# Two row stores held behind the first maxima, and a finer order of TensorE's work in three places of a two-layer transformer kernel

## The chip, the cores and the metric

The kernel runs on the 8 cores of one Trainium2 chip, with no traffic between the cores. The metric is the device time of the slowest core in microseconds (us). Each core has five engines with an instruction stream each: TensorE (PE, matrix products; its weight loads are shown apart as PEld), VectorE (DVE), ScalarE (ACT), GpSimd (POOL) and SyncE (SP), whose stream issues most of the DMAs. The engines wait for each other by semaphores. PSUM, the accumulator memory, has 8 banks of 128 partitions by 512 floats.

## The reference

The input is four sequences of 1024 tokens of width 256. With `LN` a layer norm over the 256 columns, four blocks follow each other:

```
x = x + LN(A0(LN(x)))    A0: 16 heads of 16; softmax(q k^T / 4) v, all 1024 keys; times Wout; plus its own input
x = x + LN(F0(LN(x)))    F0: 10 gate logits, softmax, best two; of these the ones under 8 are renormalised,
                             and 8 experts (256 x 256, with bias) are summed with these weights
x = x + LN(A1(LN(x)))    A1: 16 query heads of 16, one shared key and value head of 16
x = x + LN(F1(LN(x)))    F1: fft, times a sparse complex matrix, ifft, real part; plus a bias
```

Everything is float32. The kernel works with products whose operands are split in a high and a low part.

## The kernel before, in words

Core c works on sequence c // 2. It computes blocks 0 and 1 for all 1024 tokens (the 512 of its own half of the last two blocks come first), and the last two blocks for its own 512 queries.

**Attention (class `Attention`, one object for each layer).** The work goes in *periods* r. In the first layer a period is one half: one group of four heads and 512 queries (8 halves); in the second it is 128 queries of all heads (4 halves). A period has 8 steps s, one for each block of 128 keys. In a step TensorE makes four *scores* matmuls (line 966, transposed scores, one for each head of the group), ScalarE takes their exponential (line 894, 128x512 each), and TensorE multiplies the exponentials of the step before with the values (`weigh`, line 938). The softmax's maxima come from separate products, *items*: two in each step (line 916, two matmuls each), of which VectorE takes the maximum over 1024 keys (line 854, `minus_max`). Items run ahead: step s works on those of half r+1 (s < 5) or r+2 (s >= 5). When the 16 maxima of a half are there, VectorE transposes them (line 859), GpSimd splits them (lines 840, 842), one DMA stores them to DRAM (line 812) and four DMAs load them as two more rows of the query stack (line 823); the first scores matmul of the next half waits for these. For the very first half GpSimd issues both (`by_pool`), for later ones SyncE does. Before period 0 there are two periods with items only (r = -2 from s = 5, and r = -1); `place` numbers their 11 steps 0 to 10. In the last steps of a layer (r = 6 from s = 5, and r = 7, in the first layer) there are no items left: 11 *item-free* steps.

**Row stores.** In the first layer, eight *pieces* of q and k rows (128 rows by 512 tokens, high and low part, two DMAs of 256 KB each for pieces 3 to 5) go from `staging` to DRAM (`Stacks.store`, line 287) and come back in another arrangement as `q_stack` and `k_stack` (lines 302, 311). SyncE issues pieces 0 to 3, the stack loads of half 1 between them, then in r = -1 pieces 4 and 5 (`sync_stored`), then the loads of half 2, each when what it needs has landed. The maxima's path through DRAM uses the same 16 DMA engines.

**Hooks.** After each attention step `hooks.tensor` puts other work into TensorE's stream: in r = 6 and 7 of the first layer the beginning of the experts' stage (`Experts.tensor_early`): `turn_z` (four transposes of the attention's result, line 1228), `product_u` (four matmuls 128x256 with Wout, line 1243), `turn_x` (four transposes, line 1228) and `gates` (line 1257). In the second layer (`Spectral.tensor`) it puts there, by place, the queries (`SecondProjection.queries`, line 1683), the values (line 1710), the folding of the fft into one matrix (`Fold.step`, line 672, 24 matmuls 128x256) and filler matmuls that nothing reads (`keep_warm`, lines 1828 and 1980).

**Experts' stage (class `Experts`).** Tokens go in four pairs of 128-token tiles, two pairs ahead for `turn_z`, `product_u`. A pair takes four *sets* of two experts; a set is two tiles of 6 matmuls 128x512 (lines 1287 to 1289), and VectorE adds it in four instructions (line 1564) scaled by the gate's weights. The gate path of a pair is: `gates` on TensorE, `gate_logits` (VectorE), one exponential (ScalarE, line 1419), `gate_weights` (VectorE, to line 1539), `turn_weights` (TensorE, line 1265), a copy (ScalarE, line 1433), `biases` (TensorE, line 1273).

**Second layer's head (class `SecondProjection`).** The two chunks of 512 tokens are normalised, turned (line 1803), copied and multiplied: keys (line 1811), queries, values. Chunk 0 is ready before the last experts are; chunk 1 needs the last pair.

Every engine's stream is written out in the order of the code; no planner reorders it.

## Time and profile before

| | |
|---|---|
| median of 3 runs | 466.63 us (466.34 to 466.64) |
| profiled execution, its own time | 466.0 us |
| its span on the slowest core (core 2) | 464.1 us |
| spans of the 8 cores | 457.6 to 464.1 us |
| busy share: PE, DVE, ACT, POOL | 90%, 73%, 56%, 19% |
| mean granted clock of core 2 | 0.963 |
| chain that ended last: PE, DVE, ACT, DMA, issue | 65%, 14%, 10%, 4%, 3% |

The span runs from the first to the last instruction of the slowest core; the time of the execution is 1.9 us longer. Busy time of PE is modelled and contains waits between pipelined matmuls, so that 90% is not 90% of what it could do. The granted clock is a share of TensorE's full 2.4 GHz; it has two levels, 1.0 and 0.5, and 0.5 is 1.2 GHz.

### The profile page before, as it was taken

The page shows a single profiled execution, that of the slowest core. Times are in us where ns is not written, and L with a number is a line of the kernel's source. Part 1 is how long each engine was busy: PE and PEld are TensorE (multiplying, and loading weights), DVE is VectorE, ACT ScalarE, POOL GpSimd, SP SyncE. Part 2 cuts the span into 40 slices and gives each one's busy share as a digit, 9 for nine tenths or more (in the row PEclk, how much of TensorE's full clock was granted, in tenths as well). Part 3 has the DMA queues.
Part 4 walks back from the last instruction along what each step waited for, and adds up shares of the span by engine and source line. Part 5 has one row for each costly group of instructions (what it writes and reads, how often), then busy time and mean ns, then how long its engine had stood idle before and what let it go on. Part 6 is the DMA issues. An engine that isn't in the chain of part 4 may idle for free.

```text
span 464.1 us, 6196 instructions; the slowest of 8 cores (457.6 to 464.1 us)
## 1 busy us (share of the span) xinstructions
PE 418.0 (90%) x2246; PEld 214.6 (46%) x2246; DVE 340.2 (73%) x553; ACT 258.4 (56%) x499; POOL 87.3 (19%) x153
## 2 busy tenths in 40 slices
PE   7799869999999999999999898989999999999992
PEld 3575633333333333334437776765367433333341
DVE  5578657888989898985454876875976898994343
ACT  2634247778787777776762253043211677777850
POOL 6324320000313040400220333122100000101111
PEclk9889879999999999999999998999989999999996
DMA  6105461624140101030002000000000000000000
GB/s 169 40 25 138 102 138 25 114 84 127 29 116 5 48 6 45 12 108 6 0 1 79 1 1 0 1 1 1 3 0 6 0 6 0 6 0 7 11 24 11
DMA packets 16530, 17.36 MB, mean 37 GB/s; under 512 B 5930, under 2 KB 12644, under 8 KB 16500
## 3 DMA queue, kind: packets, MB, share of 16 engines
q1 hardware_dynamic: 16116, 16.84, 13.8%
q8 instruction: 18, 0.29, 0.3%
q14 instruction: 12, 0.10, 0.1%
q10 hardware_dynamic: 224, 0.07, 0.1%
q0 software_dynamic: 160, 0.05, 0.0%
HBM read 12.48 MB, written 4.33 MB: 36 GB/s over the span
## 4 chain that ended last, share of the span: by engine, by line
PE 65%; DVE 14%; ACT 10%; DMA 4%; issue 3%; POOL 2%; SPq 0%; ACTq 0%; POOLq 0%; DVEq 0%
PE psum L938 19%; PE psum L966 17%; ACT scratch L894 9%; DVE minus_max L854 6%; PE psum L916 4%; PE psum L586 3%; PE psum L672 3%; PE psum L1287 3%; PE psum L1683 2%; PE psum L1288 2%; PE psum L1289 2%; PE psum L1243 2%; DMA max_parts<-max_parts 2%; DMA x_res<-in_x 1%; PE psum L929 1%
## 5 line engine op out<-in xcount | busy, mean ns | idle before, releaser
L854 DVE TENSOR_REDUCE minus_max<-psum 128x1 f32<-128x1024 f32 x192 | 225.7, 1218 | 42.3 <-PE psum L916 41.8
L894 ACT ACTIVATE scratch<-psum 128x512 f32<-128x512 f32 x384 | 199.3, 608 | 66.3 <-PE psum L966 66.1
L938 PE MATMUL psum<-scratch,v_blocks 128*32 128x512 f32 x768 | 104.0, 614 | 2.7 <-ACT scratch L904 1.1
L966 PE MATMUL psum<-q_stack,k_stack 50*128 50x512 f32 x256 | 90.6, 457 | 14.9 <-ACT scratch L894 9.9
L916 PE MATMUL psum<-k_stack,q_stack 48*128 48x512 f32 x256 | 92.8, 466 | 4.0 <-DMA q_stack<-q_rows 1.9
L966 PEld LDWEIGHTS psum<-q_stack,k_stack 50*128 50x128 f32 x256 | 40.9, 188 | 83.0 <-ACT scratch L894 63.4
L966 PE MATMUL psum<-k_stack 50*128 50x512 f32 x128 | 42.9, 452 | 4.4 <-ACT scratch L894 3.1
L916 PEld LDWEIGHTS psum<-k_stack,q_stack 48*128 48x128 f32 x256 | 40.0, 188 | 10.1 <-DVE minus_max L854 3.8
L916 PE MATMUL psum<-k_stack 48*128 48x512 f32 x128 | 42.7, 455 | 0.2 <-DVE minus_max L854 0.2
L840 POOL TENSOR_TENSOR max_parts<-turned,zeros 128x32 fp32r<-128x32 f32 x12 | 3.0, 250 | 180.7 <-DVE turned L859 180.7
L966 PEld LDWEIGHTS psum<-k_stack 50*128 50x128 f32 x128 | 19.0, 184 | 35.3 <-ACT scratch L894 28.2
L1564 DVE SCALAR_TENSOR_TENSOR scratch<-psum,nb_t,scratch 128x256 f32<-128x256 f32 x64 | 27.0, 476 | 10.6 <-issue 5.0
L938 PEld LDWEIGHTS psum<-scratch,v_blocks 128*32 128x32 f32 x768 | 15.5, 108 | 29.3 <-ACT scratch L894 18.6
L1287 PE MATMUL psum<-staging,q_stack 128*128 128x512 f32 x64 | 27.1, 423 | 0.0
L1288 PE MATMUL psum<-staging,q_stack 128*128 128x512 f32 x64 | 25.7, 401 | 0.0
L1289 PE MATMUL psum<-staging,q_stack 128*128 128x512 f32 x64 | 25.7, 401 | 0.0
L99 ACT ACTIVATE expert_raw<-psum,row_signs_sb 112x512 fp32r<-112x512 f32 x16 | 10.9, 685 | 24.6 <-PE psum L1683 12.1
L916 PEld LDWEIGHTS psum<-k_stack 48*128 48x128 f32 x128 | 18.9, 184 | 8.6 <-DVE minus_max L854 6.0
L1912 POOL TENSOR_TENSOR spec_var<-spec_mv,eps_col 128x1 f32<-128x1 f32 x12 | 2.3, 189 | 69.9 <-DVE spec_mv L1997 69.9
L1683 PE MATMUL psum<-scratch 128*112 128x512 f32 x32 | 15.3, 607 | 0.0
L1287 PEld LDWEIGHTS psum<-staging,q_stack 128*128 128x128 f32 x64 | 12.7, 198 | 4.7 <-issue 2.3
L1289 PEld LDWEIGHTS psum<-staging,q_stack 128*128 128x128 f32 x64 | 12.4, 194 | 2.9
(190 smaller groups left out, 443.6 us busy)
## 6 DMA issues: line engine op xcount, KB each, us to landing
expert_raw<-in_expert_w SPq DMA_DIRECT2D x8, 256.0 KB, 3.0
q_stack<-q_rows SPq DMA_DIRECT2D x14, 128.0 KB, 3.6
k_stack<-k_rows SPq DMA_DIRECT2D x6, 256.0 KB, 4.5
q_rows<-staging SPq DMA_DIRECT2D x6, 256.0 KB
x_res<-in_x SPq DMA_DIRECT2D x4, 256.0 KB, 4.3
k_rows<-staging SPq DMA_DIRECT2D x4, 256.0 KB
q_stack<-q_rows SPq DMA_DIRECT2D x14, 64.0 KB, 3.2
scratch<-in_wq SPq DMA_DIRECT2D x1, 896.0 KB, 4.6
```

Source lines behind the costliest of these rows:

```text
L586: ins = pe.matmul(dst, left(a, k), right(b, k), start=(k == 0 and i == 0), stop=(k == KC - 1 and i == 2))
L672: ins = pe.matmul(m.psum[:, bank, j * D:(j + 1) * D], left[:, kc, j * P:(j + 1) * P], right[:, kc, :], start=(i == 0 and kc == 0), stop=(i ...
L854: dve.tensor_reduce(m.minus_max[:, par, unit:unit + 1], m.psum[:, bank:bank + 2, :], AX.XY, ALU.max, negate=True).then_inc(self.item_done, 1)
L894: act.activation(self.probs[s % self.P_SLOTS][:, h, :], m.psum[:, self.st_bank(r, i)[0], :], ACT.Exp, scale=SCALE).then_inc(self.exp_done, 1)
L916: ins = pe.matmul(m.psum[:, self.S_BANK + 2 * slot + kh, :], self.queries(rows, half, pair, slice(t * P, (t + 1) * P)), self.keys(rows, ha ...
L938: ins = pe.matmul(m.psum[h * VW:(h + 1) * VW, self.PV_BANK, :], self.values(r, s, h), self.probs[s % self.P_SLOTS][:, h, :], start=(s == 0 ...
L966: pe.matmul(m.psum[:, bank, :], self.keys(rows, r, h // 2, slice(s * P, (s + 1) * P)), self.queries(rows, r, h // 2, slice(0, HQ)), start= ...
L1287: pe.matmul(dst, self.x_high[par][:, k, t, :], high, start=(k == 0), stop=False)
L1288: pe.matmul(dst, self.x_high[par][:, k, t, :], low, start=False, stop=False)
L1289: ins = pe.matmul(dst, self.x_low[par][:, k, t, :], high, start=False, stop=(k == KC - 1))
L1564: dve.scalar_tensor_tensor(out=self.y[par][:, t, :], in0=m.psum[:, self.E_BANK + 2 * (s % 2) + t, half * D:(half + 1) * D], scalar=self.we ...
L1683: ins = pe.matmul(self.m.psum[StackRows.ROWS, self.Q_BANK + n % 2, :], self.m.wq1[:, k, HPS * i + pair, :], self.m.xt1[0][:, k, :], start= ...
```

## The change

The numbers in `ge(...)` and `wait_ge(...)` are semaphore counts. Five things change.

1. **Hold.** SyncE issues piece 4 only when the store of the first maxima has landed (`first_stored`), and piece 5 only when all four loads of these maxima have (`first_loaded`).
2. **Quarters.** In item-free steps of the first layer the early work of the experts' stage is called after each of the four scores matmuls (`tensor_quarter`) instead of once behind `weigh`; a `product_u` is spread over two steps, one matmul at a time, and `gates` over two quarters of a step. The second `turn_z` moves from step (6, 7) to (7, 0).
3. **Experts' stage.** TensorE: `turn_weights` goes behind the first tile of set 0; `product_u` goes ahead of `biases`; `turn_x` goes ahead of `product_u` in pair 0 and behind set 1 in the others; the second layer's first `turn` goes ahead of the last set. ScalarE: the copy of the turned weights comes right behind the exponential, `u_norm` ahead of it. VectorE: `split_low` and `gate_logits` each one set of additions later. GpSimd: the second layer's `take_rstd` ahead of one addition.
4. **Second layer's head.** Three queries, not two, come before the second chunk's turn (and four, not three, before the first item); `keep_warm` behind the turn goes; VectorE and ScalarE take rows while GpSimd computes the second chunk's scale, before they normalise.
5. **Places.** The values move from place 5 to 4, the fold from places 6 to 9 to places 5 to 8 and 10, and 3 filler matmuls stand there instead of 7. Waits for bank 6 and for the values move accordingly.

```diff
     def sync_stored(self, sp, attention, r):
         if r == -1:
+            sp.wait_ge(attention.first_stored, 16)
             self.projection.store_piece(sp, 4)
+            sp.wait_ge(attention.first_loaded, attention.MAX_LOADS)
             self.projection.store_piece(sp, 5)
...
                         if units:
                             unit_half(r, *units[side], half, kh)
+                        elif self.layer == 0:
+                            self.hooks.tensor_quarter(pe, self, r, s, 2 * side + kh)
...
+    TURN_Z, PRODUCT, TURN_X, GATES = 0, (1, 3), 4, 6
...
-        for p in self.periods():
-            now, first = self.has(p), p == 0
+        for p in range(self.PAIRS):
+            first, ahead = p == 0, self.has(p + 2)
             if first:
                 self.biases(pe, p)
                 self.experts(pe, p, 1)
                 pe.wait_ge(attention.out_done, attention.halves)
-            if self.has(p + 2):
+            if ahead:
                 self.turn_z(pe, p + 2)
-            if now and not first:
+            if first:
+                self.turn_x(pe, p + 1)
+                self.product_u(pe, p + 2)
+            else:
+                self.experts(pe, p, 0, (0,))
                 self.turn_weights(pe, p)
-                self.experts(pe, p, 0)
+                self.experts(pe, p, 0, (1,))
+                if ahead:
+                    self.product_u(pe, p + 2)
                 self.biases(pe, p)
-            if self.has(p + 2):
-                self.product_u(pe, p + 2)
-            if self.has(p + 1):
-                self.turn_x(pe, p + 1)
-            if now:
-                self.experts(pe, p, 2 if first else 1)
+                self.experts(pe, p, 1)
+                if self.has(p + 1):
+                    self.turn_x(pe, p + 1)
+            self.experts(pe, p, 2)
             if self.has(p + 1):
                 self.gates(pe, p + 1)
-            if now:
-                for s in range(3 if first else 2, self.SETS):
-                    self.experts(pe, p, s)
-            if p == self.PAIRS - 1:
+            else:
                 pe.wait_ge(self.u_ready, self.PAIRS)
                 follow.turn(pe, 0)
-                pe.wait_ge(self.wt_ready, self.PAIRS)
-                follow.keys(pe, 0)
+            self.experts(pe, p, 3)
+        pe.wait_ge(self.wt_ready, self.PAIRS)
+        follow.keys(pe, 0)
...
-    FIRST_UNITS = 3
+    FIRST_UNITS = 4
...
     def wait_values(self, pe):
-        pe.wait_ge(self.v_copied, CHUNKS)
+        pe.wait_ge(self.fold.copied, 3)
...
         self.values(pe, 0, range(CHUNK))
+        self.queries(pe, 2)
         pe.wait_ge(self.experts.added, 4 * Experts.SETS * Experts.PAIRS)
         self.turn(pe, 1)
-        self.keep_warm(pe)
         self.keys(pe, 1)
-        self.queries(pe, 2)
+        self.queries(pe, 3)
...
-    VALUES_AT = {5: 1}
+    VALUES_AT = {4: 1}
-    WARM_AT, WARM_BANK, WARM_LAST = {8: 1, 9: 2, 10: 4}, 7, 5
-    FOLD_AT = {6: range(0, 6), 7: range(6, 12), 8: range(12, 16), 9: range(16, 24)}
+    WARM_AT, WARM_BANK, WARM_LAST = {9: 1, 10: 2}, 7, 5
+    FOLD_AT = {5: range(0, 3), 6: range(3, 6), 7: range(6, 10), 8: range(10, 16), 10: range(16, 24)}
```

What SyncE's stream holds in the second half of r = -1: the two row stores, then the loads of half 2. Before:

```order
L287 DMA q_rows<-staging 8x16x512 [waits qk_low]
L287 DMA q_rows<-staging 8x16x512
L287 DMA k_rows<-staging 8x16x512 [waits qk_low]
L287 DMA k_rows<-staging 8x16x512
L311 DMA k_stack<-k_rows 32x2x1024 [waits k_stored_11,k_stored_10]
```

After:

```order
L287 DMA q_rows<-staging 8x16x512 [waits qk_low,first_stored_0]
L287 DMA q_rows<-staging 8x16x512
L287 DMA k_rows<-staging 8x16x512 [waits qk_low,first_loaded_0]
L287 DMA k_rows<-staging 8x16x512
L311 DMA k_stack<-k_rows 32x2x1024 [waits k_stored_11,k_stored_10]
```

Nothing moved in the stream; two instructions got a second wait, and all behind them wait with them.

TensorE's stream in the first item-free steps, from the first `turn_z` (line 1228 before, 1236 after) on; line 966 is the scores, 938 the product with the values, 1243 (1252 after) `product_u`. Before:

```order
L1228 MATMUL psum<-ident,z_res 128x128 x4
L966 MATMUL psum<-q_stack,k_stack 128x512 x4
L938 MATMUL psum<-scratch,v_blocks 32x512 x4
L1243 MATMUL psum<-wout,v_blocks 128x256 x4
L966 MATMUL psum<-q_stack,k_stack 128x512 x4
L938 MATMUL psum<-scratch,v_blocks 32x512 x4
L1228 MATMUL psum<-ident,z_res 128x128 x4
```

After:

```order
L1236 MATMUL psum<-ident,z_res 128x128 x4
L966 MATMUL psum<-q_stack,k_stack 128x512 x2
L938 MATMUL psum<-scratch,v_blocks 32x512 x4
L966 MATMUL psum<-q_stack,k_stack 128x512
L1252 MATMUL psum<-wout,v_blocks 128x256
L966 MATMUL psum<-q_stack,k_stack 128x512 x2
L1252 MATMUL psum<-wout,v_blocks 128x256
L966 MATMUL psum<-q_stack,k_stack 128x512
L938 MATMUL psum<-scratch,v_blocks 32x512 x4
L966 MATMUL psum<-q_stack,k_stack 128x512
L1252 MATMUL psum<-wout,v_blocks 128x256
```

The transposes now stand between the scores of their step, and the four matmuls of `product_u` between the scores of two steps, two in each.

TensorE's stream where pair 1 of the experts begins; line 1265 (1277 after) is `turn_weights`, 1287 to 1289 (1299 to 1301 after) are the experts' products. Before:

```order
L1289 MATMUL psum<-staging,q_stack 128x512
L1228 MATMUL psum<-ident,z_res 128x128 x4
L1265 MATMUL psum<-ident,nb_t 8x128 x2
L1287 MATMUL psum<-staging,q_stack 128x512
L1288 MATMUL psum<-staging,q_stack 128x512
```

After:

```order
L1236 MATMUL psum<-ident,z_res 128x128 x4
L1299 MATMUL psum<-staging,q_stack 128x512
L1300 MATMUL psum<-staging,q_stack 128x512
L1301 MATMUL psum<-staging,q_stack 128x512
L1299 MATMUL psum<-staging,q_stack 128x512
L1300 MATMUL psum<-staging,q_stack 128x512
L1301 MATMUL psum<-staging,q_stack 128x512
L1277 MATMUL psum<-ident,nb_t 8x128 x2
L1299 MATMUL psum<-staging,q_stack 128x512
```

One tile of six products now stands between the transposes of `turn_z` and those of the gate's weights.

## Rows read from the trace of the kernel before

**Rows 1.** The cores: span, mean granted clock of TensorE.

```profile
core 2: 464.1 us, clock 0.963
core 7: 463.5 us, clock 0.958
```

**Rows 2.** Timeline of core 2, 46 to 64 us: start, duration, engine, line [idle before].

```profile
46.51 4.71 SPq L287 DMA_DIRECT2D k_rows<-staging  x2
51.26 3.29 SPq L287 DMA_DIRECT2D q_rows<-staging  x2
54.60 2.57 SPq L287 DMA_DIRECT2D k_rows<-staging  x2
57.09 2.18 POOL L823 DMA_DIRECT2D q_stack<-max_parts  x4 [5.23 <-DMA max_parts<-max_parts]
63.37 1.72 SPq L311 DMA_DIRECT2D k_stack<-k_rows  x4
63.89 0.54 PE L966 MATMUL psum<-q_stack,k_stack 50*128 50x512 f32 x1 [3.46 <-DMA q_stack<-max_parts]
```

**Rows 3.** Chain of waits of core 2, 45 to 72 us: start, duration, what.

```profile
49.76 7.04 DMA max_parts<-max_parts
58.71 5.14 DMA q_stack<-max_parts
```

**Rows 4.** Stretches, cores 2, 7, 2, 2: window, length, busy time of each engine, PEclk, DMA.

```profile
66.00:68.00 2.00, 2.00 (x8) 1.32 (x7) 1.82 (x3) 1.74 (x5) 0.00 (x0) 0.50 1.02 168
...
62.00:86.00 24.00, 23.69 (x94) 8.29 (x92) 14.62 (x13) 12.77 (x25) 0.50 (x2) 0.51 0.32 51
...
286.00:288.00 2.00, 1.75 (x7) 1.58 (x8) 1.66 (x4) 0.73 (x3) 0.00 (x0) 0.52 0.00 0
...
344.00:346.00 2.00, 2.00 (x7) 1.62 (x6) 1.54 (x2) 0.00 (x0) 0.00 (x0) 0.53 0.00 0
```

**Rows 5.** Chain of waits of core 2: the first `weigh` groups of the first layer.

```profile
68.56 1.86 PE psum L938 x8
...
72.34 0.99 PE psum L938 x8
...
77.85 1.00 PE psum L938 x8
...
80.51 0.99 PE psum L938 x8
```

**Rows 6.** Timeline of core 2, item-free steps, and last their window.

```profile
216.10 1.99 PE L1243 MATMUL psum<-wout,v_blocks 128*128 128x256 f32 x8
...
218.62 2.07 ACT L894 ACTIVATE scratch<-psum 128x512 f32<-128x512 f32 x4 [1.76 <-PE psum L966]
...
222.17 1.31 PE L966 MATMUL psum<-q_stack,k_stack 50*128 50x512 f32 x4
...
226.97 0.73 PE L966 MATMUL psum<-q_stack,k_stack 50*128 50x512 f32 x4
...
241.77 1.94 PE L938 MATMUL psum<-scratch,v_blocks 128*32 128x512 f32 x8 [0.98 <-ACT scratch L894]
...
211.96:241.77 29.81, 28.27 (x173) 12.20 (x173) 13.96 (x46) 22.95 (x46) 5.85 (x11) 1.00 0.01 3
```

**Rows 7.** Timeline of core 2, experts' stage, and first its window.

```profile
245.00:310.30 65.30, 60.75 (x280) 47.70 (x279) 45.93 (x162) 19.53 (x41) 16.57 (x37) 0.97 0.04 15
...
264.00 0.38 PE L1265 MATMUL psum<-ident,nb_t 128*8 128x128 f32 x2 [1.48 <-DVE nb_t L1539]
...
310.15 1.03 PE L1803 MATMUL psum<-ident,z_res 128*128 128x128 f32 x8
```

**Rows 8.** Timeline of core 2, second layer's head, and first its window.

```profile
310.30:362.20 51.90, 50.19 (x197) 29.75 (x194) 37.99 (x50) 11.39 (x19) 4.91 (x12) 0.97 0.01 2
...
324.91 0.74 PE L916 MATMUL psum<-k_stack 48*128 48x512 f32 x4
...
360.28 2.00 PE L1980 MATMUL psum<-x_res,ident 128*128 128x256 f32 x8
...
362.20 0.50 PE L966 MATMUL psum<-k_stack 50*128 50x512 f32 x1
```

More of the change, by code:

```diff
@@ L1250, in turn_x, with gates @@
         self.turn(pe, self.XT_BANK, self.xln[pair % 2]).then_inc(self.xt_full, 1)
[L1252 to L1255 removed]
+    def gates(self, pe, pair, tiles=(0, 1)):
+        if tiles[0] == 0:
+            pe.wait_ge(self.xt_ready, pair + 1)
+            ge(pe, self.wt_ready, pair)
+        for t in tiles:
             for k in range(KC):
```

108 lines of the change are left out of this document (60 added, 48 removed).

## The prediction

> **What bounds the kernel now.** I read the cores first: eight spans from 457.6 to 464.1 us, each core with work of its own, and core 2 the last [rows 1]. Then its chain of waits: 65% of it is TensorE. So the question at each place is where TensorE stands still, or runs at half its clock, and whether the change removes that. Four places answer to it.
>
> First, the start of the first attention. GpSimd's store of the first maxima is issued at 49.76 and takes 7.04 us to land; its loads are issued from 57.09 on, the last lands 5.14 us after its issue, at 63.85 [rows 2, 3]. TensorE had nothing more to do from 63.89 - 3.46 = 60.43 on [rows 2]. Around the two transfers SyncE has row stores in flight: piece 3 from 46.51, piece 4 from 51.26, piece 5 from 54.60 [rows 2]. Piece 5 has landed at 63.37, half a microsecond ahead of the maxima: both end together, on core 2.
>
> Second, the clock. Behind that gap the granted clock is 0.50, the lower level of 1.2 GHz; on core 7 it stays there for nearly 24 us [rows 4]. What it costs is read from the distance of `weigh` groups: 68.56 to 72.34 is 3.78 us for a step, against 2.66 for 77.85 to 80.51 [rows 5]. With the lead before the first group (63.89 to 68.56, 4.67 us, against some 3.5 at full clock) and 0.2 in the next step, about 2.3 us are lost over the 7 us at 0.50 on core 2, 0.33 us for each microsecond. Core 7 lost about 8 by this price, which is why it ends as late as core 2 although it is no later at the start.
>
> Third, the item-free steps. ScalarE needs 2.07 us for a step's four exponentials, but is idle for 1.76 when TensorE puts the whole `product_u` of 1.99 us behind a step, and the step that holds the second one takes 226.97 - 222.17 = 4.80 us [rows 6].
>
> Fourth, the experts' stage and the second layer's head: TensorE is idle for 65.30 - 60.75 = 4.55 us in the one and 51.90 - 50.19 = 1.71 in the other, and each has a stretch at half clock that starts near 286 and 344 us [rows 4, 7, 8].
>
> **The change part by part**, on core 2, against the profiled execution: 466.0 us, a span of 464.1 and 1.9 around it.
>
> *Hold.* The added waits stand ahead of two stores, and SyncE's loads of half 2 are queued behind them. When does the maxima's store land? Not before 50.5, the end of its issue; not later than now, 56.80. What stays ahead of it is piece 3, whose issue ends at 51.22. Piece 5 landed 6.2 us after the end of its issue (54.60 + 2.57) with the rest of piece 4 ahead; half of that for piece 3 alone gives 54. From there to the last load it is 7.05 us now (56.80 to 63.85), with two pieces in flight; 2.5 would be the issue alone (57.09 + 2.18 from 56.80 on). With one piece of the two in flight I take 5.5: 59.5, between 53 and 63.9. That is before 60.43, where TensorE's own work ends and which nothing in the change moves. So the start comes 63.89 - 60.43 = 3.4 us sooner (0 to 3.4), and with the gap the half clock goes: 2.3 more (0 to 2.3).
>
> The Trainium skill, in "DMA: Bandwidth & Descriptors", section "Queues, rings and completion order", has a rule on either side. Each DMA engine takes packets from its queues in turn, so that GpSimd's small store passes SyncE's large ones by itself: then the hold frees next to nothing, and the time is that of the first rival. But a semaphore's increment is written only after every earlier write of that engine, across its queues: then the small transfer is counted as landed only with the large ones, which would agree with 63.37 beside 63.85 [rows 2, 3].
>
> What is late next? Piece 5 is issued at about 59.5 instead of 54.60, so that the loads of half 2 are issued at about 65.5 instead of 63.37. Their first reader is the item of step 5: 60.4 + 5 x 2.66 = 73.7. The four loads of each stack take 3.6 us to issue, to 69.1; 4.6 us are left. Counted as nothing; if the DMA engines, fully busy at 66 to 68 us [rows 4], need more, TensorE waits a microsecond or two there.
>
> *Quarters.* A step with nothing extra is bound by ScalarE, 2.07 us; TensorE needs about 0.67 for the scores and 0.99 for `weigh` [rows 5, 6]. With four transposes or the out item (half of the 1.03 of eight, and start-up [rows 7]: 0.6) TensorE needs 2.26; with half of a product (0.97) 2.64; with the gates about 2.66. Of the 11 steps four carry half a product, four a turn, one the gates, two nothing; the last ends 0.6 later. The sum is 4 x 2.64 + 4 x 2.26 + 2.66 + 2 x 2.07 + 0.6 = 27.0 us against 241.77 - 211.96 = 29.8: 2.8 us gained. Bounds: TensorE's busy time of 28.27 holds waits, and if all of it were work only 1.5 would be left; if interleaving costs a weight load at each switch, less, down to 0; and no more than 29.8 - 11 x 2.07 = 7.
>
> *Experts' stage.* What can go is the idle 4.55 us, of which 1.48 are the wait for the gate's weights alone [rows 7], and the half clock's 3.4 us, worth 1.7: 6.25. `turn_weights` now has a tile of 1.4 us ahead of it, and VectorE makes the weights before, not behind, a set of additions. What is late next is pair 3's `product_u`: it now stands directly behind set 0, but ScalarE copies its input only behind `x1_norm`, which waits for VectorE's and GpSimd's statistics. By the durations of the rows this leaves a gap of 1.6 us. Net 4.6 (0 to 6.3).
>
> *Second layer's head.* Five filler matmuls fewer, four of which take 2.00 us [rows 8]: 2.4. The wait of 1.2 us behind the first turn is now covered by the last set. The stretch at half clock is worth 1.7. Against it: 0.8 where the filler behind the second turn stood, and VectorE. With a query and two items in a step TensorE has 2.6 us of work and VectorE 2.9, so moving the fold ahead pays only where VectorE keeps pace: 1 us off. Net 3.5 (0 to 6). The rows to compare are 310.15, 324.91 and 362.20 [rows 7, 8].
>
> The sum is 3.4 + 2.3 + 2.8 + 4.6 + 3.5 = 16.6: a span of 447.5.
>
> *What comes back.* Half-clock stretches of about 3.4 us, 1.7 us each, start on every core at other places, and I counted all of core 2's away. The time is that of the slowest of eight cores, and it will have some: I put back three, 5.1 us. Span 452.6, execution 454.5; the median stands 0.6 above the profiled execution: **455.0 us**, 2.5% less.
>
> **The rivals.**
>
> *The hold only moves the collision.* Piece 4 is issued at the very moment at which the loads are, and these wait for it as they now do for piece 5. For it: landing beside each other at 63.37 and 63.85 now. Against it: one piece instead of two. Then the start and the half clock stay, 5.7 us less gained, of which core 7's and others' shorter gap may give back a little: 460.
>
> *The finer order finds the other engine.* In the experts' stage VectorE is busy for 45.9 of 65.3 us, in the head for 38.0 of 51.9; if it or ScalarE's order sets the pace, half of the 10.9 us of the three stages comes: 460.5.
>
> *Slower: half clock through an attention.* Fewer fillers and more, smaller matmuls between waits lead into the second attention at half clock, and it stays there as it did for 24 us on core 7. Price 0.33 us for each; over the 85 us of its four periods 28 us: 478. It decides, against 16.6 us gained, from 50 us at 0.50 on, and from fewer if the hold fails too. Against it: the clock came back on every core so far.
>
> *Nothing is seen.* The holds and moves cancel within the slowest core: 466.6.
>
> **How the numbers follow.** The forecast has 0.60, with a range of its own from 451 to 458.5 (one to five stretches at half clock, the quarters at 1.5); the moved collision 0.18, the other engine 0.13, half clock 0.05, nothing 0.04. The range that holds 8 in 10 reaches to both rivals at 460: 449.5 to 462.5. A measurement of this kernel tells 0.2% from no change. Faster by more than that: 0.60 + 0.18 + 0.13 = 0.91. Within: 0.04. Slower: 0.05.
>
> **What would show it.** The hold: the maxima's store lands about 4 us after its issue, not 7, the first scores matmul follows TensorE's own work within 1 us, the clock stays at 1.0 behind it, and the first `weigh` groups are 2.7 us apart. The quarters: no idle time of ScalarE over 0.7 us ahead of an exponential, and 27 us from first to last item-free step. The stage: no wait over 0.3 at `turn_weights`, a new one ahead of pair 3's `product_u`. The head: 310.15 to 362.20 shorter by 3 to 4 us. Wrong: maxima that land only with piece 4; loads of half 2 that stop TensorE in period 0; long stretches at 0.50.

## The result and the profile after

The changed kernel is slower: 471.24 us against 466.65 (medians of 19 runs each, taken in turns), a ratio of 1.008 with an interval of 1.0058 to 1.0102. Forecast were 455.0 us and 0.975. Ratios and means leave out the runs in which one half of the chip was throttled as a whole, and those over 1.5% above the fastest of the same kernel; of the latter there are three of the changed kernel (474.4 to 474.8 us) and two of the experts' stage alone (471.2 and 472.2), so that the means of these two look 0.2 and 0.3% better than with them.

Cores of the changed kernel (span, mean granted clock); before they had 457.6 to 464.1 us:

```profile
core 0: 461.5 us, clock 0.964
...
core 2: 468.0 us, clock 0.947
...
core 6: 469.2 us, clock 0.947
```

The time of a run is that of its slowest core, so I use three measures below. The *mean core* is the mean span over the eight cores and all compared runs (before 461.3, after 463.7). The *lower clock* is the time that a core spends at 1.2 GHz, 2 x (1 - mean clock) x span; it contains up to 10 us at the end of the kernel, when TensorE has little left to do (before 31.1 us, after 37.7). The *stage lengths* are read from TensorE's timeline of each of the eight cores of the profiled run:

| us | before | after |
|---|---|---|
| first scores to first `turn_z` | 149.6 to 155.6 | 148.7 to 152.7 |
| first `turn_z` to first experts' product | 29.1, 29.6, 30.0 | 33.2 on all |
| first to last experts' product | 64.5, or 66.0 to 66.7 | 62.7, or 65.8 to 65.9 |
| to the first item of the second attention | 14.6 | 14.7 |
| to its first scores | 35.6 or 37.3 | 35.9 or 37.9 |

**The start**, chain of waits of core 6 of the changed kernel (start, duration, what); it answers to [rows 3], where the store took 7.04 us and the last load 5.14:

```profile
49.65 7.23 DMA max_parts<-max_parts
...
58.79 4.14 DMA q_stack<-max_parts
...
62.97 0.51 PE psum L966
```

The store of the maxima lands no sooner. The timeline of the same core (start, duration, engine, line, [idle before]) shows, in order of time, SyncE's stores and loads around it, which answer to [rows 2], the first two item-free steps [rows 6], the new wait in the experts' stage [rows 7] and two places of the second layer's head [rows 8]:

```profile
46.29 4.90 SPq L287 DMA_DIRECT2D k_rows<-staging  x2
56.90 1.19 SPq L287 DMA_DIRECT2D q_rows<-staging  x2
62.94 1.19 SPq L287 DMA_DIRECT2D k_rows<-staging  x2
68.36 1.72 SPq L311 DMA_DIRECT2D k_stack<-k_rows  x4
...
214.87 0.73 PE L966 MATMUL psum<-q_stack,k_stack 50*128 50x512 f32 x2 [0.48 <-DVE minus_max L854]
215.53 0.66 PE L1236 MATMUL psum<-ident,z_res 128*128 128x128 f32 x4
216.12 0.73 PE L966 MATMUL psum<-q_stack,k_stack 50*128 50x512 f32 x2
216.77 1.07 PE L938 MATMUL psum<-scratch,v_blocks 128*32 128x512 f32 x8
217.77 0.49 PE L966 MATMUL psum<-q_stack,k_stack 50*128 50x512 f32 x1
218.19 0.70 PE L1252 MATMUL psum<-wout,v_blocks 128*128 128x256 f32 x2
218.82 0.50 PE L966 MATMUL psum<-q_stack,k_stack 50*128 50x512 f32 x2
219.25 0.70 PE L1252 MATMUL psum<-wout,v_blocks 128*128 128x256 f32 x2
219.88 0.49 PE L966 MATMUL psum<-q_stack,k_stack 50*128 50x512 f32 x1
...
271.41 2.65 PE L1252 MATMUL psum<-wout,fold 128*128 128x256 f32 x8 [1.88 <-ACT fold L1428]
273.99 2.07 PE L1285 MATMUL psum<-expert_b_sb,v_blocks 8*128 8x256 f32 x4
...
335.00 1.09 PE L916 MATMUL psum<-k_stack 48*128 48x512 f32 x4
...
337.91 1.09 PE L916 MATMUL psum<-k_stack 48*128 48x512 f32 x4
```

(A matmul of `product_u` is counted as x2 in these rows, as in x8 for its four.) The store lands at 56.88, 5.7 us after the end of piece 3's issue (46.29 + 4.90), though piece 4 is not issued before it has landed. On the eight cores this distance is 5.4 to 5.8 us, before and after. Only the loads are quicker: the first scores come 5.8 us after their issue on every core, against 6.2 to 6.9.

In the item-free steps four scores stood together before, in a row of 0.73 us [rows 6]. Now the row of the two ahead of the transposes is 0.73 us long as well, 0.66 of it until the transposes begin (214.87 to 215.53), and the two behind them take 0.65 again (216.12 to 216.77). A step with a transposition is 217.77 - 214.87 = 2.90 us long, with half a product 221.30 - 217.77 = 3.53; I had forecast 2.26 and 2.64. At 271.41 stands the new wait ahead of pair 3's `product_u`, 1.88 us, and behind it the products are slow. The last two rows, a query's places in the head, are 2.91 us apart; before it was 2.92, on core 2:

```profile
330.64 1.09 PE L916 MATMUL psum<-k_stack 48*128 48x512 f32 x4
...
333.56 1.09 PE L916 MATMUL psum<-k_stack 48*128 48x512 f32 x4
```

**The clock and the windows** (length, busy time of PE, PEld, DVE, ACT, POOL, then the granted clock, DMA share, GB/s), core 6; they answer to [rows 4] and to the windows in [rows 6 to 8]:

```profile
214.87:248.07 33.20, 32.23 (x176) 12.46 (x180) 14.48 (x48) 24.16 (x46) 6.64 (x12) 1.00 0.01 2
250.00:316.00 66.00, 63.87 (x288) 49.54 (x287) 47.74 (x166) 20.94 (x42) 16.52 (x37) 0.95 0.05 15
316.00:369.27 53.27, 50.30 (x185) 28.53 (x183) 38.75 (x49) 12.16 (x22) 4.78 (x12) 0.94 0.01 2
...
330.00:344.00 14.00, 13.98 (x50) 6.85 (x50) 13.98 (x15) 2.89 (x6) 1.44 (x2) 1.00 0.01 2
...
66.00:68.00 2.00, 2.00 (x9) 0.69 (x11) 1.82 (x3) 1.64 (x4) 0.00 (x0) 0.50 0.46 171
...
78.00:80.00 2.00, 2.00 (x8) 0.86 (x8) 0.96 (x1) 1.36 (x3) 0.00 (x0) 0.50 0.00 0
```

TensorE's idle time in the experts' stage fell from 4.55 to about 2.1 us, as forecast, but the clock there fell from 0.97 to 0.95. In the head VectorE is busy for 13.98 of 14 us. So is TensorE by its row, but that busy time is modelled and contains waits; who waits for whom in the same 14 us (us in total, times, longest) tells them apart:

```profile
PEld psum L916 <- DVE minus_max L854: 3.4, 5, 0.8
...
DVE minus_max L854 <- PE psum L916: 0.9, 1, 0.9
```

The half clock behind the start lasts from 64 to 81 us on this core. On all cores it is there as before.

### The profile page after: what moved, and what is told of

It reads as the page before. It is cut to its first block, busy times and chain, and to the rows that moved or that the text cites. A ratio compares the mean times of both kernels' runs of the same rounds, so it can differ in the third digit from the quotient of the medians.

```text
span 469.2 us, 6181 instructions; the slowest of 8 cores (461.5 to 469.2 us)
## 1 busy us (share of the span) xinstructions
PE 426.6 (91%) x2236; PEld 215.0 (46%) x2236; DVE 341.0 (73%) x553; ACT 260.1 (55%) x499; POOL 87.1 (19%) x153
## 4 chain that ended last, share of the span: by engine, by line
PE 67%; DVE 14%; ACT 9%; DMA 4%; issue 3%; POOL 2%; SPq 0%; ACTq 0%; POOLq 0%; DVEq 0%
PE psum L938 19%; PE psum L966 18%; ACT scratch L894 8%; DVE minus_max L854 7%; PE psum L916 4%; PE psum L586 3%; PE psum L1299 3%; PE psum L672 3%; PE psum L1300 3%; PE psum L1301 3%; PE psum L1711 2%; PE psum L1252 2%; DMA max_parts<-max_parts 2%; PE psum L929 1%; DMA x_res<-in_x 1%
## 5 line engine op out<-in xcount | busy, mean ns | idle before, releaser
L966 PE MATMUL psum<-q_stack,k_stack 50*128 50x512 f32 x256 | 95.8, 466 | 14.0 <-ACT scratch L894 9.5
L938 PE MATMUL psum<-scratch,v_blocks 128*32 128x512 f32 x768 | 105.6, 622 | 2.1 <-ACT scratch L894 1.0
L916 PE MATMUL psum<-k_stack,q_stack 48*128 48x512 f32 x256 | 94.7, 474 | 3.6 <-DVE k_stack L107 1.6
L966 PEld LDWEIGHTS psum<-q_stack,k_stack 50*128 50x128 f32 x256 | 42.3, 191 | 90.5 <-ACT scratch L894 65.4
L916 PE MATMUL psum<-k_stack 48*128 48x512 f32 x128 | 43.9, 457 | 1.6 <-DVE minus_max L854 1.5
L99 ACT ACTIVATE expert_raw<-psum,row_signs_sb 112x512 fp32r<-112x512 f32 x16 | 11.0, 688 | 26.6 <-PE psum L1711 10.8
L1299 PEld LDWEIGHTS psum<-staging,q_stack 128*128 128x128 f32 x64 | 12.4, 194 | 4.7 <-issue 2.5
L586 PE MATMUL psum<-q_stack,w_parts 128*128 128x512 f32 x48 | 13.9, 427 | 0.0
```

The source lines that it names most:

```text
L586: ins = pe.matmul(dst, left(a, k), right(b, k), start=(k == 0 and i == 0), stop=(k == KC - 1 and i == 2))
L916: ins = pe.matmul(m.psum[:, self.S_BANK + 2 * slot + kh, :], self.queries(rows, half, pair, slice(t * P, (t + 1) * P)), self.keys(rows, ha ...
L938: ins = pe.matmul(m.psum[h * VW:(h + 1) * VW, self.PV_BANK, :], self.values(r, s, h), self.probs[s % self.P_SLOTS][:, h, :], start=(s == 0 ...
L966: pe.matmul(m.psum[:, bank, :], self.keys(rows, r, h // 2, slice(s * P, (s + 1) * P)), self.queries(rows, r, h // 2, slice(0, HQ)), start= ...
L1299: pe.matmul(dst, self.x_high[par][:, k, t, :], high, start=(k == 0), stop=False)
```

## The experiments

All kernels ran in five rounds beside the kernel before, 4 to 13 executions of each. A part alone is the kernel before with that part's edits and no others. "Mean core" and "lower clock" of the kernel before were 461.1 to 461.4 and 31.0 to 31.3 us in all these runs.

| kernel | ratio (interval) | mean core | lower clock |
|---|---|---|---|
| quarters alone | 1.0107 (1.008 to 1.0134) | 464.4 | 32.1 |
| all but the quarters | 1.0038 (1.0001 to 1.0076) | 461.4 | 41.7 |
| hold alone | 0.9985 (0.9958 to 1.0011) | 460.5 | 32.3 |
| experts' stage alone | 1.0017 (0.9971 to 1.0063) | 461.8 | 38.0 |
| head and places alone | 1.0023 (0.9997 to 1.005) | 461.6 | 31.6 |
| hold and six fillers | 1.0069 (1.0043 to 1.0094) | 461.4 | 26.6 |
| piece 3 held too | 0.9942 (0.9921 to 0.9963) | 459.5 | 31.0 |
| early work behind the scores | 0.9966 (0.9947 to 0.9985) | 459.8 | 30.7 |
| product in the middle | 1.012 (1.0079 to 1.0161) | 463.6 | 31.8 |
| the same, other order of heads | 1.0023 (0.9996 to 1.005) | 460.5 | 31.9 |
| piece 3 held, behind the scores | 0.9928 (0.9901 to 0.9956) | 457.7 | 30.4 |
| + the change's stage and head | 0.9994 (0.9975 to 1.0012) | 458.8 | 39.6 |
| + mended stage and head | 0.9908 (0.9877 to 0.9939) | 454.5 | 34.6 |
| + mended stage, old head | 0.9866 (0.9852 to 0.9881) | 454.5 | 32.8 |
| + mended stage, head, fillers | 0.9866 (0.9852 to 0.988) | 454.1 | 31.7 |
| mended stage, old head, all held | 0.9914 (0.9879 to 0.9949) | 457.8 | 35.6 |

### Which part costs

**Quarters alone.**

> The kernel before with the quarters alone (tensor_quarter in the item-free steps). In the changed kernel the stretch from the first turn_z to the first experts' product became 33.19 us instead of 29.14 on all cores. Theory of switches: each change of TensorE between a scores matmul and a full 128-row product costs about 0.2 us, and the finer order has many more of them; then the stretch is 33.2 here too, and the whole 4 us slower than before: 470.5 (ratio 1.007 to 1.011). Rival, the stretch is long because of what surrounds it (the later start of the second turn_z, the experts' stage's new order reaching ahead): then the stretch alone is 29 to 31 and the whole within 1 us of before.

Measured: 33.2 us on seven cores and 33.7 on one; ratio 1.0107. The surroundings have no part in the longer stretch, and the quarters alone lose at least what the whole change loses. The parts do not add up in the time: 1.0107 and, without the quarters, 1.0038, against 1.008 together.

**All but the quarters.**

> The changed kernel with the quarters undone: the early work of the experts' stage stands behind weigh again, all else of the change stays. Theory of switches: the stretch is back at 29.1 and the whole about 4 us less than the changed kernel: 466 to 467, ratio to before 0.999 to 1.002, as hold, experts' stage and head together give back what they gain. Rival, the other parts are worth what I forecast and were hidden by the quarters: ratio 0.985 or lower.

Measured: 29.1 to 29.6 us, ratio 1.0038: the other four parts bring nothing together. The mean core is that of before, but it spends 10.6 us more at the lower clock.

**Hold alone.**

> The kernel before with the two held row stores alone. Theory: the maxima's store waits for piece 3, which is not held, so it still lands 7 us after its issue and 5.6 to 5.8 us after the end of piece 3's issue; only the loads land sooner (6.0 instead of 7.05 us after the store). Start of the first scores about 1 us sooner, half clock behind it stays, whole ratio 0.996 to 1.000. Rival of the record (the hold frees the path): start 3.4 us sooner, whole 5 us less, ratio 0.988. Rival against it: the later loads of half 2 hold TensorE in period 0 or shift the clock's drops, ratio 1.002 or more.

Measured: the store lands 7.0 to 7.5 us after its issue, the first scores come 5.8 us after the loads', and the half clock behind stays. Ratio 0.9985: at most a gain of 0.4%.

**Experts' stage alone.**

> The kernel before with the experts' stage's new order alone. From the first to the last experts' product it was 64.5 us (no stretch at half clock) or 66.0 (one) before, and 62.7 or 65.9 in the changed kernel. Theory A: the order itself is worth 1.8 us and the new stretch at half clock near 270 us comes from it: then 62.7 on cores without and 65.9 on cores with the drop, and the whole gains 0 to 1.5 us on the slowest core, ratio 0.997 to 1.001. Theory B: the drop near 270 us comes from the quarters ahead of it: then no core drops there, all are at 62.7, and the ratio is 0.994 to 0.997.

Measured: 62.7 to 62.8 us on four cores, 63.5 to 67.5 on the four with a fall of the clock between 234 and 278 us. On three of these it falls at 262 to 266 us, behind the new wait, and with all but the quarters it does so on five. So the quarters don't call it (theory A). The time to the first item is 15.7 to 16.7 us on six cores (14.6 before): the old head doesn't fit the new stage.

**Head and places alone.**

> The kernel before with the second layer's head and the places alone (parts 4 and 5 of the change). Theory: it gains nothing, because VectorE sets the pace there: from the first item of layer 2 to its first scores 35.9 us without a stretch at half clock and 37.9 with one (before 35.6 and 37.3), ratio 1.000 to 1.004. Rival, the record's price (3.5 us gained) holds where the experts' stage ahead is the old one: ratio 0.992 to 0.995.

Measured: 16.3 us to the first item (14.6 before), then 36.6 to 37.9; ratio 1.0023. The head brings no gain; with the old stage ahead it loses another 1.7 us at its start.

### Why the quarters cost 4 us

**Early work behind the four scores, ahead of `weigh`.**

```diff
-        if (r, s) == (last - 1, 6) and quarter % 2 == 0:
-            self.product_u(pe, 0, (0,), (quarter // 2,))
+        if (r, s, quarter) == (last - 1, 6, 3):
+            self.product_u(pe, 0, (0,))
```

(and so for the other products, the turns and the gates)

> The kernel before with the item-free steps' early work spread as in the change over the same steps (half a product in each of four), but each piece in one place, between the last scores matmul of a step and weigh, not between the scores. Theory of switches: what cost 4 us was the switching between the scores; with one switch in and one out in each step as before, the stretch from the first turn_z to the experts takes 27 to 28.5 us (29.14 before, 33.19 with the quarters), ratio 0.995 to 0.999. Rival, spreading a product over two steps costs by itself (a step with work needs more than ScalarE's 2.07 us wherever the work stands): 29.5 to 31 us, ratio 1.001 to 1.005.

Measured: 28.7 us on all cores, ratio 0.9966. The spreading over steps is sound, though it gains 0.4 us and not 2.8; what costs 4.5 us is the place between the scores. Core 1, two half-product steps, in which four scores stand together:

```profile
210.88 0.96 PE L966 MATMUL psum<-q_stack,k_stack 50*128 50x512 f32 x4
...
213.82 0.73 PE L966 MATMUL psum<-q_stack,k_stack 50*128 50x512 f32 x4
214.49 1.13 PE L1250 MATMUL psum<-wout,v_blocks 128*128 128x256 f32 x4
```

**The half product in one piece, in the middle of the scores** (the same edit with quarter 1 instead of 3, turns and gates as in the change).

> The quarters alone, with each half of a product in one place, between the second and the third scores matmul, instead of one matmul behind the first and one behind the third; turns and gates as in the change. A turn in that place made its step 2.90 us (2.25 behind weigh), a half product cut in two made it 3.53 (2.64 forecast). Theory, each interruption of the scores costs by itself, about 0.45 us: four steps have one instead of two, the stretch is 33.2 - 1.8 = 31.4 us, ratio 1.005 to 1.008. Rival, the scores in the middle lose their pairing once and for all by the first interruption, and the second is nearly free: 32.5 to 33.2 us, ratio 1.008 to 1.012.

Measured: 32.56 us, ratio 1.012. One interruption or two, nearly the same: the theory fell, the rival stands.

**The same with another order of heads.**

```diff
     BLOCK_AT = (1, 3, 0, 2)
+    BLOCK_AT_FREE = (1, 0, 3, 2)
...
+    def blocks(self, r, s):
+        free = self.layer == 0 and r * KT + s >= (self.halves - 2) * KT + self.NEXT_AT
+        return self.BLOCK_AT_FREE if free else self.BLOCK_AT
```

> The kernel before this one in the series (quarters alone, all early work between the second and the third scores matmul; 32.56 us from the first turn_z to the experts), with the four heads of a step in another order in the item-free steps: heads 1, 0, 3, 2 instead of 1, 3, 0, 2, so that the two scores on either side of the inserted work read different halves of the q and k rows. In the traces two scores of the same half take 0.66 us, as four unsplit do, while two of different halves (the middle pair of the quarters) take 0.43. Theory, the loss is that of running side by side: each pair takes 0.43 to 0.45 instead of 0.66, nine split steps gain 0.4 us each, the stretch is 28.5 to 29.3 us, ratio 0.998 to 1.001. Rival, it is the switch to and from the 128-row products whatever the scores read: 32 to 32.6 us, ratio 1.009 to 1.012.

Measured: 29.23 us against 32.56, with the same inserted work at the same places and as many changes between the scores and 128-row products. A half-product step of this kernel, core 1, TensorE's timeline:

```profile
212.10 0.49 PE L971 MATMUL psum<-q_stack,k_stack 50*128 50x512 f32 x2
212.52 1.13 PE L1255 MATMUL psum<-wout,v_blocks 128*128 128x256 f32 x4
213.58 0.50 PE L971 MATMUL psum<-q_stack,k_stack 50*128 50x512 f32 x2
214.01 1.07 PE L943 MATMUL psum<-scratch,v_blocks 128*32 128x512 f32 x8
```

and of the kernel with the old order:

```profile
214.01 0.73 PE L966 MATMUL psum<-q_stack,k_stack 50*128 50x512 f32 x2
214.67 1.13 PE L1250 MATMUL psum<-wout,v_blocks 128*128 128x256 f32 x4
215.73 0.73 PE L966 MATMUL psum<-q_stack,k_stack 50*128 50x512 f32 x2
216.39 1.06 PE L938 MATMUL psum<-scratch,v_blocks 128*32 128x512 f32 x8
```

A pair of scores lasts 0.42 us (212.10 to 212.52) where its heads lie in different halves of the rows, and 0.66 (214.01 to 214.67) where they lie in the same. Four scores in a row last 0.67 too (213.82 to 214.49 in the kernel with the work behind the scores): heads 1 and 3 lie in one half of the rows, 0 and 2 in the other, and the two halves run side by side. The interruption between pairs of one half put all four one behind the other. In the change itself the scores of a half-product step stand as one, two and one, 0.42, 0.43 and 0.42 us (rows at 217.77, 218.82 and 219.88 above), 1.27 in place of 0.67. By 0.66 us more in each of the eight steps with inserted work (the expectation counted nine) 5.3 us would be lost; 3.9 reach the stretch (32.56 against 28.7). That the rest lies beside ScalarE's work is likely, not shown. The Trainium skill, in "TensorEngine Tiling (Array Packing)", section "Key Properties", has both candidates: different tiles can work in parallel, and a change of the tiling mode drains the engine. The two kernels have equally many changes of mode, so the first rule explains the difference between them and the second doesn't; that a drain adds something to each remains possible within the 0.5 us that 29.23 lies over 28.7.

### What the maxima's store waits for

**Piece 3 held too.**

```diff
         self.load_ones(sp)
-        self.store_piece(sp, 3)
...
             sp.wait_ge(attention.first_stored, 16)
+            self.projection.store_piece(sp, 3)
             self.projection.store_piece(sp, 4)
```

> The held stores with piece 3 held as well: pieces 3 and 4 are issued when the store of the first maxima has landed, piece 5 when their loads have. Theory: the maxima's store waited for piece 3, so it lands about 2 to 2.5 us after its issue instead of 7.2; the loads then fly beside piece 3 and land 5 to 6 us later, near 58 us, ahead of TensorE's own work, so that the first scores follow it at once (idle under 1 us). Against it stand the loads of half 2, which are issued 5 us later (about 73 us) and are wanted at 74: TensorE waits there 3 to 5 us, ratio 0.998 to 1.006. Rival, the store needs 7 us by itself whatever is in flight: then it lands no sooner than now, near 56, the pieces follow it, and the loads of half 2 come so late that the ratio is 1.01 or more.

Measured: the store lands 3.8 to 5.0 us after its issue, not 2 to 2.5 but well under 7, and the start is at 57.5 to 61.1 us instead of 60.3 to 63.9. No core waited for the loads of half 2. Ratio 0.9942: the best single edit. Core 0, chain of waits:

```profile
48.82 4.53 DMA max_parts<-max_parts
...
55.25 4.78 DMA q_stack<-max_parts
```

**All three pieces held until the loads have landed**, on a later base (mended stage, old head).

```diff
-            sp.wait_ge(attention.first_stored, 16)
+            sp.wait_ge(attention.first_loaded, attention.MAX_LOADS)
             self.projection.store_piece(sp, 3)
             self.projection.store_piece(sp, 4)
-            sp.wait_ge(attention.first_loaded, attention.MAX_LOADS)
             self.projection.store_piece(sp, 5)
```

> The kernel with piece 3 held, early work behind the scores, mended experts' stage and old head (ratio 0.987), but with pieces 3, 4 and 5 all held until the loads of the first maxima have landed. Theory: beside the loads nothing flies, so that the first scores come 4.5 to 5.5 us after their issue (6.6 with two row stores beside them, 5.8 with one), TensorE's own work ends last on most cores (idle under 0.7 us ahead of the first scores), and the start is 0.5 to 1.5 us sooner. The loads of half 2 are issued 1 us later than now (near 67) and land by 73, in time: ratio 0.983 to 0.987. Rival, they land too late and TensorE waits for them in period 0 for 1 to 4 us: ratio 0.988 to 0.995. Second rival, the loads need 6.6 us whatever flies: start as now, ratio 0.986 to 0.989.

Measured: both the theory and the first rival. Core 4, chain of waits:

```profile
48.04 3.87 DMA max_parts<-max_parts
53.81 1.83 DMA q_stack<-max_parts
60.54 6.51 DMA k_rows<-staging
70.27 5.48 DMA q_stack<-q_rows
```

With nothing beside them the last load takes 1.83 us, not 4.8 to 5.1 as in its base, and no core waits ahead of the first scores for more than 0.2 us. But the loads of half 2 are late: seven of the eight cores stand still for them for 2.6 to 6.2 us near 75 us, with half clock behind. Ratio 0.9914, against 0.9866 of its base. The row stores must get through by about 73 us whatever their order; the hold only chooses who pays.

This kernel also shows something on the clock. On cores 0, 1, 2 and 6 it fell at 61 to 64 us all the same, although TensorE had hardly stood still before (9.76 of 10 us busy on core 0); on cores 3, 4, 5 and 7 it held there. Core 0, windows:

```profile
52.00:62.00 10.00, 9.76 (x56) 5.93 (x58) 8.04 (x7) 5.38 (x14) 3.35 (x5) 0.99 0.30 86
62.00:65.00 3.00, 3.00 (x16) 0.89 (x8) 1.47 (x3) 1.20 (x4) 0.00 (x0) 0.50 0.53 203
```

### What the idle time does to the clock

**Hold and six filler matmuls ahead of the wait.**

```diff
+            if self.layer == 0 and r == 0 and i == 0:
+                self.before.fill(pe)
```

> The kernel before with the two held row stores, and six filler matmuls of 128x256 (that nothing reads) in TensorE's stream just ahead of its wait for the first maxima. With the hold alone TensorE idles for 2.1 to 3.1 us there and the granted clock is 0.50 behind it for 6 to 24 us. Theory of the gap: the idle time calls the half clock; filled, the clock stays at 1.0 or comes back within 8 us on every core, the stretch from the first scores to the first turn_z is 149.6 us on all cores, and the slowest core gains 2 to 5 us: ratio 0.988 to 0.994. Rival, the half clock has another cause (it falls at 22, 48 and 62 us on cores whose TensorE is busy there): clock as before, and six fillers end later than the wait by up to 0.5 us, ratio 0.998 to 1.001.

Measured: a split. On cores 4, 5 and 7, where 1.6 to 2.1 us of idle time were left, the clock fell at 62 us as before. On cores 0, 1, 2, 3 and 6, with 0.5 us or none, it didn't fall there (on core 1 it fell at 66). Core 0 and core 7, windows:

```profile
62.00:64.00 2.00, 2.00 (x11) 1.45 (x12) 0.00 (x0) 0.04 (x1) 0.00 (x0) 1.00 0.20 24
...
284.00:286.00 2.00, 2.00 (x8) 1.63 (x7) 1.83 (x5) 1.72 (x4) 0.00 (x0) 0.53 0.00 0
...
62.00:80.00 18.00, 17.60 (x68) 6.10 (x70) 11.84 (x11) 9.96 (x20) 0.25 (x1) 0.53 0.47 95
```

The five are also the cores whose clock had fallen near 48 us, so that their own work ended later. With the hold alone seven cores had that earlier fall too, idled for 1.6 to 3.0 us, and all fell again at 60 to 64 us. So in this kernel, without the idle time ahead of the first scores, the lower clock behind them stayed away on four cores and came late on one. It is not the only cause: with all pieces held (above) four cores fell there without it. And the kernel is slower (1.0069). On core 0 the fillers end 1.3 us behind the maxima; the clock fell between 280 and 292 us on all eight cores, whether it had fallen at 62 or not (on four of them before, on none with the hold alone), which makes the stretch of the experts 65.8 to 66.5 us long against 64.5; and the cores lie further apart (their spans scatter by 3.6 us, against 2.1 with the hold alone). Why is not explained.

**Piece 3 held and early work behind the scores.**

> The kernel before with the two edits that made it faster by themselves: piece 3 held too (alone 0.994), and the early work of the item-free steps behind the four scores (alone 0.997); experts' stage and head as before. Theory, they add up, as they lie 150 us apart: ratio 0.989 to 0.993, mean span of a core 3 to 3.5 us less. Rival, the slowest core is set by where the half clock falls, and the edits only shift that: ratio 0.994 to 0.997.

Measured: 0.9928, mean core 3.4 us less: they add up.

**The same with the change's stage and head.**

> The changed kernel with piece 3 held too and the early work behind the scores; experts' stage and head as in the change. Theory: stage and head take 3 us off a core at full clock and give it back by 10 us more at the lower clock, in two stretches on nearly every core (behind the new wait at pair 3's product_u, and in the second layer's head): ratio 0.992 to 0.998, not better than the kernel with the old stage and head. Rival, the half clock of the stage came from the quarters and hold: ratio 0.983 to 0.988.

Measured: 0.9994. The stage and the head give nothing even here, with 8 to 9 us more at the lower clock.

**The same with the stage mended.**

```diff
-                if ahead:
-                    self.product_u(pe, p + 2)
                 self.biases(pe, p)
-                self.experts(pe, p, 1)
+                self.experts(pe, p, 1, (0,))
+                if ahead:
+                    self.product_u(pe, p + 2)
+                self.experts(pe, p, 1, (1,))
```

> As the kernel before this one, but in pair 1 of the experts pair 3's product_u stands behind biases and the first tile of set 1, so that TensorE has 2.5 us of other work while ScalarE copies its input; the wait of 1.88 us (which I had forecast at 1.6) should be gone. Theory, this wait calls the half clock near 268 us: then no core drops there, first to last experts' product is 61 to 62 us (62.7 to 65.9 with it), and the ratio is 1.9 to 4 us (0.004 to 0.008) below that of the kernel before this one. Rival, the clock falls there for the work done ahead of it, whatever the wait: the wait goes, the drop stays, 64 us on the cores that have it, 0.001 to 0.003 gained.

Measured: 60.5 to 60.6 us on all eight cores; no core leaves the full clock between 250 and 300 us. Ratio 0.9908. Core 5 without the mend, TensorE's timeline (on cores 0, 1, 2, 3, 5 and 7 the clock falls behind this row):

```profile
264.31 3.08 PE L1252 MATMUL psum<-wout,fold 128*128 128x256 f32 x8 [1.89 <-ACT fold L1427]
```

and core 3 with it, where `product_u` waits for nothing and takes 1.89 us instead of 3.08:

```profile
263.51 1.89 PE L1252 MATMUL psum<-wout,fold 128*128 128x256 f32 x8
```

One wait of 1.9 us was worth 2.2 us on the cores that kept their clock and up to 7 on those that lost it.

**Mended stage with the old head, and mended stage with the new head and its fillers back.**

> The best kernel so far (piece 3 held, early work behind the scores, mended experts' stage, ratio 0.991) with the second layer's head and places as before. Theory: the head's new order is worth nothing by itself but fits the stage, whose last set now stands behind the second layer's first turn; without it the time from the last experts' product to the first item is 15.7 to 16.6 us instead of 14.7, and from there to the first scores 35.6 to 37.3 instead of 35.8 to 37.9: ratio 0.990 to 0.994. Rival, the head's order brings half clock on every core and costs more than it gives: ratio 0.985 to 0.989.

> The best kernel so far with the filler behind the second turn and seven at places 9 and 10 (instead of three) put back. Theory of the record (fewer fillers lead to half clock): the stretch near 328 us goes or is rarer, the lower clock takes 3 us less per core, and fillers cost at most 1.2 us: ratio 0.987 to 0.991. Rival, the clock falls in the head for another reason, since TensorE is busy for 10.0 of 10 us just ahead of it: it falls as often, and the fillers cost 0.5 to 1.5 us: ratio 0.992 to 0.995.

Measured: 0.9866 both, the fastest kernels here (459.98 and 459.60 us; 466.15 before in the same runs). The fillers are worth 0.4% to the new head, though seven cores still fall to the lower clock between 324 and 340 us; what is gone is the fall behind 345 us, which six of eight cores had without them. The new head is worth nothing by either comparison.

## Why the prediction was wrong

The time came out 16.2 us above the forecast. (The sum's own terms give 455.1 and not 455.0.) The term that turned the sign is that of the quarters, 2.8 us gained on paper and 4.1 lost (33.2 against 29.1); the hold, the stage and the head, 13.8 us less 5.1 taken back, brought nothing together (1.0038 without the quarters).

1. **Hold: the step "half of that for piece 3 alone gives 54" failed.** The store takes as long with piece 3 alone in flight as with pieces 3 and 4: 5.4 to 5.8 us from the end of piece 3's issue before and after, at most 6.3 in any trace with piece 3 ahead. Only without piece 3 is it quicker. The rule of the Trainium skill that I had set beside this ("DMA: Bandwidth & Descriptors", "Queues, rings and completion order": an increment only after every earlier write of that DMA engine) agrees with both rows, 7.23 us with and 4.53 without piece 3. Shared time of the DMA engines fits less well: shortly before the store lands they are busy for 0.40 of the time before (core 2) and 0.13 after (core 6), and it lands no sooner:

```profile
54.00:56.00 2.00, 2.00 (x15) 1.50 (x15) 0.33 (x1) 0.65 (x2) 0.00 (x0) 1.00 0.40 92
...
54.00:56.00 2.00, 2.00 (x15) 1.51 (x15) 0.86 (x1) 0.65 (x2) 0.00 (x0) 0.96 0.13 45
```

That it is the order of the writes, and not another way of queueing behind piece 3, no run separates. I read the rows as collision with pieces 4 and 5, which were issued later than the small store. The forecast start, 3.4 us sooner, was 0.4 us sooner on the mean of the eight cores. The loads' part did shrink: 6.05 us from the store's landing to theirs, 5.5 forecast, 7.05 before. That the half clock goes with the gap held on four of the five cores whose gap fillers closed, and on four of eight with all pieces held; in the changed kernel 2.1 to 3.1 us of gap were left.
2. **Quarters: the sum of durations failed, by 6.2 us (27.0 forecast, 33.2 measured).** I added up half a product at 0.97 us and scores at 0.67, the latter from rows in which four scores stood together. That 0.67 is a price of four matmuls side by side and not four times a single one: cut as the change cuts them, they take 1.27. The half product cut in two takes 1.26, not 0.97 (218.19 to 218.82 and 219.25 to 219.88). "If interleaving costs a weight load at each switch, less, down to 0" stood in the bounds, but the end was put at no gain instead of a loss. With the same work outside the scores it is 28.7, of 29.1 before. There the steps with transposes take the 2.25 us of the forecast, but half-product steps 2.73 to 2.94, not 2.64, and the gates' step 3.23, not 2.66. So 4.5 of the 6.2 us come from the place between the scores, and 1.7 from steps that were priced too low even so.
3. **Experts' stage: taking its half clock as gone failed; the wait itself was priced nearly right.** The wait at `turn_weights` went, and the new one ahead of pair 3's `product_u` is 1.88 us (1.6 forecast). At full clock the stage gained 1.8 us, not 2.9; and on five of eight cores a stretch of some 7 us at half clock stands behind the new wait, 3.1 us more; with the wait mended, no core has it. I had counted the stage's half clock as gone and put three stretches back in the sum without asking which wait would call them, although a wait with half clock behind it stood in my own rows [rows 2, 4].
4. **Head: 3.5 us forecast, none came.** The distance of two places was 2.92 us before and is 2.91 now; VectorE is busy for 13.98 of 14 us, and TensorE's weight loads wait 3.4 of these for it. The rival "the finer order finds the other engine" describes it. The fillers whose removal I booked as 2.4 us gained had saved more than they cost: put back, they are worth 0.4% of the time.
5. **Rivals.** The hold's rival was right that 3.4 us would not come, for another reason (piece 3, not piece 4). None of the rivals had a loss in the item-free steps. The slower one, half clock through an attention, did not occur; the stretch behind the start lasts 7 to 17 us. A chance of 0.91 for faster rested on five gains, the hold's two taken at the top of their bounds, and on bounds of which none reached below nothing.

## What to carry to other kernels

Before inserting work between matmuls, see whether the rows that price them show them one at a time or side by side; insert behind the group, or order the group so that each part of it still fills the array. Here a small transfer counted as landed only when the large one issued ahead of it was through, so the one to hold is that which is issued before it, and only while the held ones' readers have slack. A new wait of TensorE cost its length here, and on the cores that lost the clock behind it about three times that; of eight cores the slowest is likely one of these. A gap closed is no promise that the clock holds.

## What was not expected of the hardware

- Two scores matmuls of 50 rows by 512 last 0.42 us together if they read different halves of the partitions and 0.66 if the same; four, two on each half, last 0.67.
- A 128-partition store of maxima takes 3.6 to 5.3 us from issue to landing with nothing issued shortly ahead of it, 6.6 to 7.6 behind 512 KB of row stores; the last of four loads of 4 KB takes 1.7 to 1.8 us alone and 4.1 to 6.1 beside the row stores.
- With no idle time over 0.2 us ahead of the first scores the clock still fell there on four of eight cores. Why, and why the stretch at the lower clock behind them lasts 7 us on one core and 24 on another of the same kernel, stays open; so does why the clock fell near 285 us on all eight cores of the kernel with fillers.
